# Decoder layer on one core: keys by head, reordered low parts and turned blocks, later weight casts, last outputs by halves

## The diff under test

- The keys of group `g+1` come in two DMAs of 512 KB, one per head, each with its own semaphore. Each waits for the scores of the same head in group `g`. The first is issued ahead of the values, the second right behind them. PE waits for each half ahead of its own scores.
- On SP, `load_probs_t(g, 1)` stands directly behind `store_blocks(g, 1)`, ahead of `fetch_queries(g+2)`, in group 0 too.
- On DVE, `low_for_queries(g+1, 2)` and `(g+1, 3)` move from the start of `pair(g+1)` to the end of `pair(g)`, ahead of `add_out(g, 6)` and `(g, 7)`; `row_scales(g, 0, 0)` moves ahead of the second head's maxima. In group 0, low part 0 moves ahead of two of K1's takes and `row_scales(0, 1, 1)` behind the low parts 2 and 3. Pair 1 is in the loop.
- On POOL, `normalise_probs(0, 1)` moves ahead of `add_mask(1, 1)`, and the casts of the last stage's weights (`low_ffn`) come in pairs 3 to 6. On ACT they come (`high_ffn`) in pairs 2 to 5.
- The output weights of group 15 are split into buffers of their own (`wo_last`, where the first weight buffer was), by ACT once the last product is done and by POOL between its two `normalise_probs`.
- In `last_out`, `weigh_head_values(15, 1)` is done by halves of the tokens: the first half, `part(2, 0)`, `part(3, 0)` and the four outputs of the first half, then the second half and its outputs. DVE splits the second half after its third add.

```diff
-            def load_keys(g):
-                sp.dma_start(kt[:, :, :, :].rearrange("p i j n -> p (i j n)"), keys[g]).then_inc(k_loaded, 16)
+            def load_keys(g, j):
+
+                sp.wait_ge(scores_done, 2 * PAIR * (g - 1) + 2 * j + 4)
+                sp.dma_start(kt[:, j, :, :].rearrange("p j n -> p (j n)"),
+                             keys[g, :, cols(j, T)]).then_inc(k_loaded[j], 16)
...
             def refill(g, first=False, ahead=2):
 
+                load_keys(g + 1, 0)
                 sp.wait_ge(pv_done, 2 * PAIR * g + 2)
                 load_values(g)
+                load_keys(g + 1, 1)
                 store_blocks(g, 0)
                 load_probs_t(g, 0)
-                next_keys(g + 1)
                 store_blocks(g, 1)
+                load_probs_t(g, 1)
                 if ahead == 2:
                     fetch_queries(g + 2)
-                load_probs_t(g, 1)
                 next_out(g + 1)
...
-            def low_out(g):
+            def low_out(g, to=wo):
...
+            normalise_probs(0, 1)
             add_mask(1, 1)
-            normalise_probs(0, 1)
             low_out(0)
...
                 normalise_probs(g, 0, last)
+                if last:
+                    low_out(g, wo_last)
                 normalise_probs(g, 1, last)
-                low_out(g)
                 if not last:
+                    low_out(g)
                     add_mask(g + 1, 0)
                     add_mask(g + 1, 1)
 
-            for g in range(1, 2 + FFN_PARTS):
-                pair(g, (lambda: low_ffn(g - 2)) if g > 1 else None)
-            with pool.Fori(2 + FFN_PARTS, GROUPS - 1) as g:
+            for g in range(1, 3 + FFN_PARTS):
+                pair(g, (lambda: low_ffn(g - 3)) if g > 2 else None)
+            with pool.Fori(3 + FFN_PARTS, GROUPS - 1) as g:
...
-                weigh_head_values(g, 1, last=True)
+                weigh_head_values(g, 1, (0,), last=True)
 
                 part(2, 0)
+                pe.wait_ge(probs_t1_copied, 1 + PAIR)
                 part(3, 0)
-                for b in range(B):
-                    if b % HALF == 0:
-                        pe.wait_ge(ot_lo_ready, 2 * HEADS + 1 + b // HALF)
-                    if b >= 6:
-                        pe.wait_ge(out_added, B * GROUPS + b - 6 + 1)
-                        part(b, 0)
+                pe.wait_ge(ot_lo_ready, 2 * HEADS + 1)
+                for b in range(HALF):
+                    part(b, 1).then_inc(out_done, 1)
+                weigh_head_values(g, 1, (1,), last=True)
+                for b in (6, 7):
+                    pe.wait_ge(out_added, B * GROUPS + b - 6 + 1)
+                    part(b, 0)
+                pe.wait_ge(ot_lo_ready, 2 * HEADS + 2)
+                for b in range(HALF, B):
                     part(b, 1).then_inc(out_done, 1)
...
                 if last:
+                    act.wait_ge(product_done, SLOTS * (FIRST + GROUPS))
+                    high_out(g, wo_last)
                     copy_last_probs(0)
-                act.wait_ge(out_done, B * (g + 1))
-                high_out(g)
+                else:
+                    act.wait_ge(out_done, B * (g + 1))
+                    high_out(g)
...
-            for g in range(1, 1 + FFN_PARTS):
-                pair(g, lambda: high_ffn(g - 1), first=g == 1)
-            with act.Fori(1 + FFN_PARTS, GROUPS - 1) as g:
+            pair(1, first=True)
+            for g in range(2, 2 + FFN_PARTS):
+                pair(g, lambda: high_ffn(g - 2))
+            with act.Fori(2 + FFN_PARTS, GROUPS - 1) as g:
...
             take(K1, 0, kt)
+            low_for_queries(1, 0)
             take(K1, 1, kt)
             turn_probs(0, 0, 0)
             turn_probs(0, 0, 1)
             take(K1, 2, kt)
-            low_for_queries(1, 0)
             low_for_queries(1, 1)
             row_scales(0, 1, 0)
-            row_scales(0, 1, 1)
             low_for_queries(1, 2)
             low_for_queries(1, 3)
+            row_scales(0, 1, 1)
...
-                if not first:
-                    low_for_queries(g, 2)
-                    low_for_queries(g, 3)
                 take(n, 0, qt)
...
+                row_scales(g, 0, 0)
                 for i in range(2):
                     maxima(PAIR * g + 2, 1, probs[1], i)
-                row_scales(g, 0, 0)
                 row_scales(g, 0, 1)
...
                     turn_probs(g, 1, 0)
                     turn_probs(g, 1, 1)
+                    low_for_queries(g + 1, 2)
+                    low_for_queries(g + 1, 3)
                 add_out(g, 6)
                 add_out(g, 7)
...
-            split_head_out(GROUPS - 1, 1)
+            split_head_out(GROUPS - 1, 1, (0,))
...
                 if b:
                     row_stats(2, b - 1)
+                if b == 2:
+                    split_head_out(GROUPS - 1, 1, (1,))
```

More of the change, by code:

```diff
@@ L200, in decoder_kernel @@
         v_stored = sem("v_stored")
-        k_loaded = sem("k_loaded")
+        k_loaded = [sem(f"k_loaded{j}") for j in range(PAIR)]
         v_loaded = sem("v_loaded")
@@ L779, in weigh_head_values @@
                     pe.wait_ge(out_added, B * g + HALF)
-                for i in range(2):
+                for i in halves:
                     if last:
```

32 lines of the change are left out of this document (16 added, 16 removed).

## What the kernel has to compute

```python
x = x + attn(layernorm(x), Wqkv, bqkv, Wo, bo)              # one head of 128
x = x + xattn(layernorm(x), ctx, mask, position_bias, ln_weight, w_q, w_k, w_v, w_out)
x = x + ffn(layernorm(x), base_W, router_W, lora_A, lora_B)  # 8 experts, rank 16, top 2

# xattn, per head h of 32, the last line over all heads:
q, k, v = rmsnorm(hidden) @ w_q.T, ctx @ w_k.T, ctx @ w_v.T
score = softmax(where(mask, q @ k.T + position_bias[h], -inf))
out = hidden + concat(score @ v) @ w_out.T
```

## Where the time went without the edit

| | |
|---|---|
| median of 3 runs | 923.35 us |
| the profiled execution | 922.49 us |
| its span, first to last instruction | 920.7 us |
| PE busy | 853.0 us (93%) |
| DVE busy | 695.9 us (76%) |
| ACT busy | 408.6 us (44%) |
| POOL busy | 369.1 us (40%) |
| mean granted TensorE clock | 0.983 |

### Its profile

The page is one execution under the profiler, slowest core; times in us unless marked ns, Lnnn a source line. Parts: engine busy times, 40 slices in busy tenths (PEclk is TensorE's granted clock), DMA queues, the critical chain, the costliest instruction groups (busy, mean ns, idle before and its releaser), DMA issues.

```text
span 920.7 us, 14128 instructions
## 1 busy us (share of the span) xinstructions
PE 853.0 (93%) x4288; PEld 708.0 (77%) x4288; DVE 695.9 (76%) x1116; ACT 408.6 (44%) x1064; POOL 369.1 (40%) x331
## 2 busy tenths in 40 slices
PE   5799998999999999988399999999999999999898
PEld 4677786877777888776388888888888888888787
DVE  7877775677786666569088889888898888978664
ACT  3543343665434444354155435544355543544220
POOL 3312333332444223264145665445654456533200
PEclk9999999999999999999599999999999999999999
DMA  8026665555666667645447666656766667665002
GB/s 274 12 92 147 150 138 137 138 149 144 152 149 163 190 159 138 143 141 162 144 101 201 203 196 183 191 162 194 205 177 183 175 193 205 172 171 143 1 1 92
DMA packets 229265, 139.78 MB, mean 152 GB/s; under 512 B 138992, under 2 KB 205680, under 8 KB 225520
## 3 DMA queue, kind: packets, MB, share of 16 engines
q1 hardware_dynamic: 229232, 139.38, 56.2%
HBM read 90.07 MB, written 49.28 MB: 151 GB/s over the span
## 4 chain that ended last, share of the span: by engine, by line
PE 45%; DVE 28%; issue 9%; DMA 6%; POOL 5%; SPq 3%; ACT 2%; DVEq 1%; POOLq 0%; ACTq 0%
PE bank L646 37%; DVE w_lo L1384 9%; DVE acc L1256 5%; PE bank L785 5%; DMA probs_t<-by_blocks 3%; POOL weighed L602 3%; PE bank L700 2%; DVE probs L1325 2%; DVE neg_max L1330 2%; DVE turned L1476 2%; DVE probs L1357 2%; DVE st L1393 1%; DMA values<-turned 1%; SPq L420 1%; DMA ffn_raw<-in_w_lora_b 1%
## 5 line engine op out<-in xcount | busy, mean ns | idle before, releaser
L1055 ACT COPY st<-bank 128x512 f32<-128x512 f32 x192 | 112.5, 587 | 248.5 <-PE bank L646 247.8
L646 PE MATMUL bank<-ctx_hi,w_hi 128*128 128x512 f32 x448 | 179.8, 401 | 15.8 <-DVE st L1393 7.6
L646 PE MATMUL bank<-ctx_hi,w_lo 128*128 128x512 f32 x448 | 175.4, 392 | 0.0
L646 PE MATMUL bank<-ctx_lo,w_hi 128*128 128x512 f32 x448 | 175.3, 391 | 0.0
L1393 DVE TENSOR_TENSOR st<-bank,st 128x512 f32<-128x512 f32 x144 | 98.4, 688 | 73.2 <-PE bank L646 73.0
L534 POOL TENSOR_TENSOR w_sum<-raw 128x256 f32<-128x256 f32 x48 | 39.5, 823 | 267.8 <-PE bank L646 240.1
L602 POOL TENSOR_TENSOR weighed<-probs,row_scale 128x512 f32<-128x512 f32 x64 | 70.2, 1110 | 140.9 <-DVE row_scale L1346 135.5
L1384 DVE TENSOR_TENSOR w_lo<-w_sum,w_hi 128x512 fp32r<-128x512 f32 x96 | 103.4, 1087 | 25.3 <-POOL w_sum L542 19.9
L646 PEld LDWEIGHTS bank<-ctx_hi,w_hi 128*128 128x128 f32 x448 | 84.4, 188 | 45.7 <-issue 10.9
L646 PE MATMUL bank<-x_hi,w_hi 128*128 128x512 f32 x224 | 92.2, 412 | 24.1 <-ACT st L1055 19.0
L1384 DVE TENSOR_TENSOR w_lo<-raw,w_hi 128x256 fp32r<-128x256 f32 x96 | 92.0, 958 | 23.3 <-ACT w_hi L1047 23.3
(11 more groups left out here) (140 smaller groups left out, 1486.1 us busy)
## 6 DMA issues: line engine op xcount, KB each, us to landing
raw<-in_weights SPq DMA_DIRECT2D x128, 256.0 KB, 3.5
values<-turned SPq DMA_DIRECT2D x64, 256.0 KB, 4.3
v<-values SPq DMA_DIRECT2D x64, 256.0 KB, 4.5
by_blocks<-probs SPq DMA_DIRECT2D x30, 512.0 KB, 3.6
probs_t<-by_blocks SPq DMA_DIRECT2D x120, 128.0 KB, 2.9
keys<-st SPq DMA_DIRECT2D x14, 1024.0 KB, 4.9
st<-keys SPq DMA_DIRECT2D x14, 1024.0 KB, 6.2
acc<-in_x SPq DMA_DIRECT2D x8, 256.0 KB, 6.3
```

What stands on the lines that cost most here:

```text
L646: ins = pe.matmul(out_ap, lhs[a], rhs[b], start=start and k == 0, stop=stop and k == n - 1, skip_group_check=again)
L1055: act.copy(to[:, i, j, :], (y, other, y, y)[which][:, :]).then_inc(act_took, 1)
```

## A guess before measuring

PE was taken as the bound, its standstills as the possible savings. Terms 21.5 + 13.9 + 2.5 + 0.4 = 38.3 us off 922.49 give 884.2; with 0.86 added for the median, 885.0; range 882.5 to 896.

## Measured

New time over old: 0.9588, so faster.

The changed kernel takes **886.0 us**, the median of 4 runs (884.34 to 887.64), beside 922.46 us for the kernel before (4 runs, 921.27 to 923.68): a ratio of 0.9588, interval 0.9554 to 0.9623, so 36.5 us less. The forecast was 885.0. Its profiled execution took 887.64 us, the longest of the four, with a span of 885.9 us.

What follows compares the result with a forecast made beforehand.

Steps and rivals of the forecast that it cites:

- The stall: Group 2: PE's wait behind ACT's early weight cast goes, 21.46 us: 19.17 of standstill, 2.29 of half clock.
- The load is issued where it was: Group 2: the last stage's weight load keeps its issue point while its casts move, leaving 8 us after landing.
- Rival B: Stall in group 2: last weights land after ACT's pair 2 ends, standstill only moves; 10 us back, 895 us; chance 0.03.
- The loop: Groups 3 to 15: PE's waits go, period falls from 28.87 to 27.75 us, 13.9 in all; bounds nothing and 13.9.
- The floor of 27.75: Loop period without waits: the shortest old period, 28.26 us, less the 0.51 of slot 3.
- slot 3 and the late blocks: Later groups: PE loses 0.51 us at slot 3 to low part 2; second head's turned blocks late in some, once 0.80.
- Rival A: The loop keeps part of its waits: 892 us at half of the 13.9, 899 with all kept; chance 0.20.
- The keys: SP's queue: keys right behind the scores delay the first head's store by 1 us, between nothing and 4.0; cover 3.4.
- rival C: SP's queue: keys delay the first head's store by 8.1 us, blocks 4.7 late in 14 groups, 951 us; chance 0.03.
- The start of group 1: Low part 0 is made earlier; group 0's values start at 405.5, not 408.05: 2.5 us, bounds 1.6 and 2.7.
- The short half clock after the standstill is in that figure: Start of group 1: the 2.5 us gain includes the half clock that follows PE's standstill.
- The last outputs: Group 15: PE's 0.92 us wait for `wo_lo` goes, but `ot_lo` limits; 0.4 us for the whole, bounds 0 and 1.3.

Runs made afterwards that it cites:

- kernels 1 and 2: First: the kernel before with only the last stage's weight casts later, 906.31 us. Second: the changed kernel with those casts in their old groups, 904.8 us.
- Kernel 3: The kernel before with only DVE's low parts 2 and 3 moved ahead of adds 6 and 7: 910.65 us.
- kernel 4: The kernel before with only SP's queue changed (keys by head, second head's blocks loaded ahead of `fetch_queries`): 910.35 us.
- kernel 5: The changed kernel with both key halves back between the first head's load and the second head's store: 888.25 us.
- Kernels 6 to 8: The changed kernel with one, two and four more 512 KB DMAs ahead of the first head's store: 889.88, 888.81 and 945.8 us.
- kernel 9: The changed kernel with the old order of DVE and POOL between K1 and group 1: 887.86 us.
- Kernel 10: The changed kernel with group 15's second head in one piece again, output weights still in their own buffer: 888.94 us.

## Review

### Why the prediction was right, step by step

The forecast was 885.0 and the range 882.5 to 896. The median of 886.0 lies inside, and the mechanism of the two large terms is shown. The small ones weren't all right. That the median is within 1 us is partly luck: the terms of the sum came to 37.7 us and not 38.3, 2.9 us were lost outside it in the two traces, and the median then lay 1.6 us below the profiled execution, where the forecast had set it 0.86 above.

**The stall, 21.46 predicted, 21.46 measured** in the period of group 2. Its cause is shown from both sides, by kernels 1 and 2. One step was wrong without effect: "The load is issued where it was". It goes out 2.3 us earlier (20.1 us behind the outputs in pair 1, where it was 22.4), since SP's queue has no wait for low part 3 in it any more. Rival B thus had less ground than its 0.03.

**The loop, 13.9 predicted, 14.14 measured.** The floor of 27.75 that came from the two starts of the earlier trace rows is met: 27.74 is the mean of the changed kernel, 27.70 its shortest period. What the text had wrong is the split. It treated slot 3 and the late blocks as two separate losses, with the low parts worth 0.51 a group. Kernel 3 shows that the low parts alone bring the plain loop to 27.70, and kernel 4 that SP's order alone leaves 28.23. Rival A didn't come in the changed kernel, but kernel 5 shows its form: four groups at 28.45, the last three of them because POOL's `low_out` started 0.5 to 0.7 us ahead of low part 2. It costs 0.7 us a group there, where the text had reckoned 0.3 if POOL wins. In pair 3 the changed kernel has 0.8 us of lead there (485.95 and 486.74), less than the "over 2 us" that the text counted on, and 1.5 us in group 10.

**The keys, "between nothing and 4.0 us of delay I take 1".** The store takes 3.3 us where it took 2.6, so 0.7. The cover was taken as 3.4 us and is 3.7. Kernels 6 to 8 give the price: 2.9 us for the first extra MB, 3.3 for the second. The 8.1 us of rival C would therefore have needed over 2 MB more than the change puts there (9.5 - 2.6 = 6.9 us at 2 MB).

**The start of group 1, 2.5 predicted, 2.25 measured, of which 1.6 are not shown to be the order's.** PE started group 1 at 401.23 - 393.35 = 7.88 us after slot 2 and not 9.34, as reasoned. The turned blocks then bind, also as reasoned: their load is issued 10.00 us after slot 2 (403.35 - 393.35), where it was 9.69 (401.22 - 391.53), and these 0.3 us are about what the term falls short (its last transfer lands at 407.53, and PE starts the values at 407.62). The failing step is that the half clock belongs to the standstill ("The short half clock after the standstill is in that figure"): kernel 9 has the standstill of 2.22 us and full clock. Only 0.64 us are of the order. The other 1.6 go with the clock, whose absence isn't shown to follow from the order, so that the measured number comes near the forecast is partly luck.

**The last outputs, 0.4 predicted, -0.17 measured**, below the bound of 0. The first of these rows is the wait for the split that gates the outputs now, on PE; the second and third are DVE beside POOL's `low_out`; the fourth is the split of the second half, on DVE, all in the changed kernel:

```profile
822.33 0.47 PE L650 MATMUL bank<-wo_last_hi,ot_hi 128*128 128x512 f32 x1 [0.62 <-DVE ot_lo L1382]
...
813.57 2.13 DVE L1360 TENSOR_TENSOR row_scale<-inv,has_key 128x4 f32<-128x4 f32 x1
...
813.30 2.39 POOL L567 TENSOR_TENSOR wo_last_lo<-raw,wo_last_hi 128x1024 fp32r<-128x1024 f32 x1 [2.40 <-ACT wo_last_hi L1176]
...
832.19 0.69 DVE L1382 TENSOR_TENSOR ot_lo<-bank,ot_hi 128x512 fp32r<-128x512 f32 x1 [0.39 <-ACT ot_hi L1022]
```

`ot_lo` took the place of `wo_lo` as foreseen, and POOL held a `row_scale` for 2.13 us without effect, as foreseen. Early cast: 0.33 for the 0.4. Halves: with both edits DVE's adds start 0.91 us sooner than in the kernel before (828.63 - 807.02 = 21.61 against 22.52). Kernel 10, without the halves, has 22.20, so the halves bring 0.59 of it, not 1.3. Against that DVE's own chain gets longer by the split of the second half between the adds and the wait ahead of it, 0.69 + 0.39 = 1.08: from its third add to its fourth it takes 2.27 us and not 1.19. That makes 0.33 + 0.59 - 1.08 = -0.16, beside -0.17 measured. The failing step is the price of the halves: the text had put the added operation on ACT (0.9) and had not counted DVE's.

**Outside the sum**, the change got 1.8 us worse before `K1` and 1.0 us worse at the end, both with a lower granted clock in that stretch. In the first stage the code is the same, and `K1` slot 2 lies between 390.4 and 394.2 us in all the traces here, so that is spread between executions. It goes with the clock: in the six traces whose mean granted clock in the stretches 20 to 40 and 145 to 165 us is 0.91 or more, slot 2 comes at 390.4 to 391.9, in the eight with 0.87 or less at 392.9 to 394.2. At the turn of the rows, 8 of the 11 traces with the low parts moved had a stretch at half clock there and none of the three others (the kernel before and kernels 1 and 4) did. Whether the moved low parts make it likelier is not settled. It costs 1.0 to 1.2 us: from the turn to the end takes 47.5 to 47.7 us in these eight and 46.4 to 46.5 in the other six.

### What to carry to other kernels

A wait in a loop is priced by the start-to-start time of the bottleneck engine, and the shortest period in the old trace, less the one wait that it still contains, is a good floor: 27.75 was forecast, and the plain loop came to 27.70 to 27.74. Two waits of one loop needn't be two losses: undo each alone before they are added up, since the earlier one (here a low part of 0.6 us that stood behind an operation of 2.4) can be what makes the later one. Where work is cut in halves to start sooner, count the operations that the cut adds on the engine that is last, not only on the one that feeds it.

### What the runs showed of the hardware that was not expected

- The change took 56 us off DVE's busy time (695.9 to 639.6) with as many instructions as before; the low parts' move alone took 32 (663.7 in kernel 3), SP's order alone 1 (694.8 in kernel 4). An operation of DVE with both inputs in SBUF that starts behind POOL's is counted as busy while it is held: 2.35 us for 0.64, 2.13 for 0.16. POOL's is lengthened less when it comes second (2.74 for 2.40).
- Beside the casts the loop can run in two rhythms with the same instructions: 27.7 us in the changed kernel, 28.45 in kernel 5, where one wait of PE of 0.40 us put DVE behind POOL and the next two groups stayed so without a new one. It rests on one trace, and waits of up to 2.72 us for the first head's blocks did not set it off.
- The store of 512 KB took 2.6 us with nothing ahead of it, 3.3 with keys issued 3.5 us before, 6.2 and 9.5 with 1 and 2 MB more, and 6.6 right behind 1 MB. With 2 MB more in each group, the periods vary from 29.8 to 34.2 us, the longest with half clock beside the wait.
- Between traces of nearly the same program, stretches at half clock near 30 and 152 us are longer, shorter or (near 30) missing, and one at the turn of the last rows comes and goes, each time with 1 to 2 us. The stretch near 400 us is different: all four traces of the kernel before and of those made onto it have it, none of the other ten.
